# The causal mask of the row maxima: from VectorE's reduction into small products on TensorE

### Which function is being tuned?

```python
x = x + _L0_attn_ref(xn, ...) + _L0_ffn_ref(xn, ...)     # xn = layernorm(x)
xn = _layernorm(x, axis=-1)
# _L1_attn_ref, s = 2048, 16 heads, HEAD_DIM = 16
scores = jnp.einsum('bhqd,bhkd->bhqk', q, k)
causal = jnp.arange(s)[:, None] < jnp.arange(s)[None, :]
scores = jnp.where(causal, -jnp.inf, scores)
attn = jax.nn.softmax(scores / np.sqrt(HEAD_DIM).astype(np.float32), axis=-1)
ctx = jnp.einsum('bhqk,bhkd->bhqd', attn, v).transpose(0, 2, 1, 3).reshape(b, s, d)
x = x + ctx @ W_o_w.T + W_o_b + _L1_ffn_ref(xn, ...)
```

### Which lines change?

On the diagonal, the mask is added in PSUM. Each diagonal unit's score product now leaves its accumulation open, and two bf16 products (64 rows, 128 x 128) add it to the last 128 columns: a one-hot matrix times rows of 0 and -1e30, for the queries 0 to 63 and 64 to 127. The products of head `e` use the partitions of half `e`. The plan puts the second head's diagonal unit right after the first's; the mask products of both follow the second's score product, alternating between the halves, and only then are the two units signalled. VectorE takes a plain maximum of each unit; its junk output and the wait that went with it are gone. The mask comes by one DMA in float32 and is cast once to bf16 by a new step `mk`.

```diff
+        if b == NB - 1:
+            plan.insert(plan.index(("q", b, 0)), ("mk",))
...
-    return stage1_plan() + plan + [("into3",)] + loads[EARLY:] + first[1:] + plan3
+    plan = stage1_plan() + plan + [("into3",)] + loads[EARLY:] + first[1:] + plan3
+
+    twins = [s for s in plan if s[0] == "mx" and s[4] == s[1] and s[5] == 1]
+    alone = [s for s in plan if s not in twins]
+    both = []
+    for s in alone:
+        both.append(s)
+        if s[0] == "mx" and s[4] == s[1]:
+            both.append(s[:5] + (1,))
+    return both
...
-        cmask = sb("cmask", [P, BLK], F32, early, RIGHT)
-        junk = sb("junk", [P, 2, BLK], BF16, early, RIGHT)
+        mask_raw = sb("mask_raw", [P, 4, P], F32, early, RIGHT)
+        mask = sb("mask", [P, 4, P], BF16, early, RIGHT)
...
-                    pe.matmul(bank_of(step)[:, 0:w], qs[slot][rows, tiles(i)], k_stack(j, p)[rows, c * BLK:c * BLK + w],
-                              start=True, stop=True).then_inc(S["mx_done"], 1)
+                    mm = pe.matmul(bank_of(step)[:, 0:w], qs[slot][rows, tiles(i)],
+                                   k_stack(j, p)[rows, c * BLK:c * BLK + w], start=True, stop=c < j)
+                    if c < j:
+                        mm.then_inc(S["mx_done"], 1)
+                    elif e == 1:
+
+                        wait(pe, "mask_set", ("mk",))
+                        for half in range(2):
+                            for head in range(2):
+                                o = bank_of(("mx", j, p, i, c, head))
+                                rows = tiles(head, P // 2)
+                                mm = pe.matmul(o[:, w - P:w], mask[rows, half, :], mask[rows, 2 + half, :],
+                                               start=False, stop=half == 1)
+                                if half == 1:
+                                    mm.then_inc(S["mx_done"], 1)
...
+                elif kind == "mk":
+                    wait(dve, "o_gate", last("out"))
+                    dve.wait_ge(S["mask_in"], 16)
+                    dve.tensor_copy(mask[:], mask_raw[:]).then_inc(S["mask_set"], 1)
                 elif kind == "mx":
                     _, j, p, i, c, e = step
-                    units = at["mx_done", step] - 1
-                    scores = bank_of(step)
-                    if units == 0:
-                        dve.wait_ge(S["cmask_in"], 16)
-
-                        wait(dve, "o_gate", last("out"))
                     wait(dve, "mx_done", step)
                     to = mxp[:, (j * PAIRS + p) % 2, TPB * e + i, c:c + 1]
-                    if c < j:
-                        dve.tensor_reduce(to, scores[:], AX_X, ALU.max).then_inc(S["mx_red"], 1)
-                    else:
-                        w = (i + 1) * P
-                        if units >= 2:
-                            dve.wait_ge(S["mx_red"], units - 1)
-                        dve.tensor_tensor_reduce(junk[:, units % 2, 0:w], scores[:, 0:w], cmask[:, BLK - w:], 1.0, 0.0,
-                                                 ALU.add, ALU.max, to).then_inc(S["mx_red"], 1)
+                    w = BLK if c < j else (i + 1) * P
+                    dve.tensor_reduce(to, bank_of(step)[:, 0:w], AX_X, ALU.max).then_inc(S["mx_red"], 1)
```

More of the change, by code:

```diff
@@ L252, in whole_plan @@
             plan += take(len(head))
-    return stage1_plan() + plan + [("into3",)] + loads[EARLY:] + first[1:] + plan3
+    plan = stage1_plan() + plan + [("into3",)] + loads[EARLY:] + first[1:] + plan3
[7 more added lines that the diff above has]
+    return both
 SIGNALS3 = {
     "ld": [],
+    "mk": [("mask_set", 1)],
     "mx": [("mx_done", 1), ("mx_red", 1)],
@@ L399, in build @@
         names |= {"x_first", "x_rest", "z_bias_in", "qv_in", "gate_up_in", "down_in", "const_in", "mhalf_set",
-                  "small2_in", "large2_in", "vec2_in", "ones_set", "ones_stored", "vv_set", "cmask_in", "ident_in"}
+                  "small2_in", "large2_in", "vec2_in", "ones_set", "ones_stored", "vv_set", "mask_in", "ident_in"}
         names |= {f"staged{b}{which}" for b in range(NB) for which in range(2)}
@@ L553, in _ @@
                         wait(sp, "o_gate", last("out"))
-                        sp.dma_start(cmask[:], A["causal"]).then_inc(S["cmask_in"], 16)
+                        sp.dma_start(mask_raw[:], A["causal"]).then_inc(S["mask_in"], 16)
                     if s == NSTK - 1:
@@ L1318, in padded @@
         return np.pad(w, pad)
-    keys = np.arange(BLK)[None, :] - (BLK - P)
     lanes = np.arange(P)
@@ L1348 @@
         "head_mask": np.where(lanes[:, None] // DH == lanes[None, :] // DH, f32(0.5), f32(0.0)),
-        "causal": np.where(keys > lanes[:, None], f32(NEG), f32(0.0)),
+        "causal": np.tile(np.stack([(lanes[None, :] == half + lanes[:64, None]).astype(f32) for half in (0, 64)]
+                                   + [np.where(lanes[None, :] > half + lanes[:64, None], f32(NEG), f32(0.0))
+                                      for half in (0, 64)], 1), (2, 1, 1)),
     }
```

### Where does the old version spend its time?

How to read it: one execution, slowest core, us unless ns; L and a number is a source line. 1 busy time by engine, 2 the same in 40 slices (tenths; PEclk the granted TensorE clock), 3 DMA queues, 4 the chain that set the end, 5 groups by cost and what they waited for, 6 DMA issues and landing times.

```text
span 989.6 us, 17011 instructions
## 1 busy us (share of the span) xinstructions
PE 856.6 (87%) x5944; PEld 572.4 (58%) x5944; DVE 664.9 (67%) x1574; ACT 429.3 (43%) x624; POOL 237.2 (24%) x279
## 2 busy tenths in 40 slices
PE   3789989898758989887898999979999989999997
PEld 2568787787736878764654554435444445444444
DVE  5653847657577574756267588857888877878961
ACT  3331322323033232222243466535666655666775
POOL 3751725525144242422121011100101000000010
PEclk9799999899869999999768799959999979989999
DMA  9000000000121121231212112211212112111000
GB/s 307 2 0 2 0 2 0 1 1 1 57 93 65 64 82 61 93 123 57 80 56 76 36 61 63 61 33 55 63 37 69 56 41 63 42 42 42 1 2 23
DMA packets 26241, 49.81 MB, mean 50 GB/s; under 512 B 3312, under 2 KB 12272, under 8 KB 25376
## 3 DMA queue, kind: packets, MB, share of 16 engines
q1 hardware_dynamic: 26160, 48.72, 15.6%
HBM read 33.77 MB, written 14.81 MB: 49 GB/s over the span
## 4 chain that ended last, share of the span: by engine, by line
PE 59%; DVE 20%; issue 9%; ACT 4%; DMA 2%; POOL 2%; SPq 0%; DVEq 0%; ACTq 0%; POOLq 0%
PE bank L768 15%; PE bank L728 14%; PE bank L436 11%; PE pairB L436 5%; PE pairA L436 5%; DVE mxp L1165 5%; PE pairB L748 3%; PE pairA L748 2%; DMA qs<-mT 1%; PE bank L777 1%; DVE tg L1028 1%; DVE hr L1033 1%; DVE stat L940 1%; DVE xn L949 1%; DVE hr L1151 1%
## 5 line engine op out<-in xcount | busy, mean ns | idle before, releaser
L1165 DVE TENSOR_REDUCE mxp<-bank 128x1 f32<-128x512 f32 x384 | 243.3, 683 | 36.2 <-PE bank L728 35.1
L728 PE MATMUL bank<-ks,qs 48*128 48x512 f32 (+3 forms) x640 | 236.0, 438 | 34.2 <-DVE mxp L1165 12.8
L915 ACT ACTIVATE pr<-pairA 128x1024 f32<-128x1024 f32 (+1 forms) x160 | 150.3, 939 | 156.8 <-PE pairA L748 155.9
L728 PEld LDWEIGHTS bank<-ks,qs 48*128 48x128 f32 x640 | 112.4, 200 | 146.5 <-issue 137.4
L768 PE MATMUL bank<-pr,vv 128*32 128x256 f32 (+1 forms) x2304 | 181.1, 402 | 0.0
L1304 POOL TENSOR_SCALAR_AFFINE_SELECT pr<-pr 128x256 f32<-128x256 f32 x128 | 51.6, 408 | 459.7 <-ACT pr L915 459.4
L915 ACT ACTIVATE pr<-pairB 128x1024 f32<-128x1024 f32 (+2 forms) x160 | 136.0, 850 | 24.2 <-PE pairB L748 18.6
L1170 DVE CUSTOM_DVE_ANT_0 junk<-bank,cmask 128x128 bf16<-128x128 f32 (+3 forms) x256 | 117.4, 485 | 31.3 <-PE bank L728 30.3
L748 PE MATMUL pairA<-qs,ks 49*128 49x512 f32 (+1 forms) x320 | 106.5, 461 | 7.4 <-DMA qs<-mT 7.2
L768 PEld LDWEIGHTS bank<-pr,vv 128*32 128x32 f32 x2304 | 69.3, 115 | 71.9 <-issue 35.3
L748 PE MATMUL pairB<-qs,ks 49*128 49x512 f32 (+2 forms) x320 | 86.4, 402 | 3.4 <-ACT pr L915 2.5
(11 more groups left out here) (150 smaller groups left out, 1155.0 us busy)
## 6 DMA issues: line engine op xcount, KB each, us to landing
ks<-scr_k SPq DMA_DIRECT2D x16, 392.0 KB
scr_q<-qks SPq DMA_DIRECT2D x24, 256.0 KB
scr_k<-qks SPq DMA_DIRECT2D x24, 256.0 KB
qs<-scr_q SPq DMA_DIRECT2D x64, 96.0 KB
ks<-scr_k SPq DMA_DIRECT2D x16, 294.0 KB
ks<-scr_k SPq DMA_DIRECT2D x16, 196.0 KB
out_y<-yo SPq DMA_DIRECT2D x16, 128.0 KB, 1.7
ks<-scr_k SPq DMA_DIRECT2D x16, 98.0 KB
```

The costliest lines, as they stand in the source:

```text
L728: pe.matmul(bank_of(step)[:, 0:w], qs[slot][rows, tiles(i)], k_stack(j, p)[rows, c * BLK:c * BLK + w], start=True, stop=True).then_inc(S[" ...
L915: act.activation(pr[:, g % 4, :, off:], gu[g % 2][:, :, off:], ACT.Exp, scale=QK_SCALE)\
L1165: dve.tensor_reduce(to, scores[:], AX_X, ALU.max).then_inc(S["mx_red"], 1)
```

### How long did it take before?

| what | before |
|---|---|
| median of three runs | 989.78 us |
| the profiled execution, and its span | 991.33 us, 989.6 us |
| busy share of the span: TensorE, VectorE, ScalarE, GpSimd | 87%, 67%, 43%, 24% |
| chain that ended last: TensorE, VectorE | 59%, 20% |
| 650 to 750 us: TensorE, VectorE busy, granted clock | 91.61 us, 76.44 us, 0.92 |
| 750 to 850 us: the same | 92.16 us, 82.25 us, 0.95 |
| 850 to 989 us (139 us): the same | 126.12 us, 97.00 us, 0.98 |
| one masked maximum without its readout: shortest, median, longest | 277, 486, 693 ns |
| one plain maximum over 512 scores: the same | 678, 681, 693 ns |

### Did it help?

New time over old: 1.0221, so slower.

The kernel after takes 1011.0 us (median of four runs, 1008.02 to 1015.05), beside 989.12 us for the kernel before. The ratio is 1.0221, 95% interval 1.0175 to 1.0266: slower by 2.2%, or 21.9 us; whether the loss is above 2% the interval leaves open. Medians are of all runs, while a ratio and its interval leave out those in which the chip was in its slower state.

The account below looks back on a forecast made before the run. The prediction took TensorE as the leading engine, with VectorE almost level. It summed +19 us for mask products, -10 for VectorE and -5 for pairing to +4 us: 994 us, range 979 to 1010.

Parts of the forecast that it names:

- +19 us for the mask products: On TensorE, 512 small bf16 products cost 19 to 38 us, of which 13 to 25 us reach the end; +19 us.
- -10 us for VectorE: On VectorE, not the leading engine, a third to a half of 25 us saved counts: 8 to 12 us.
- -5 us for the pairing: On TensorE, both heads' diagonal score products side by side share time in opposite row halves: 5 us saved with the losses.
- the change puts both heads of every diagonal unit side by side; where they stood apart that saves up to 0.2 us, say 40 times: Score products on TensorE: two in opposite row halves take 0.40 us together, as one alone does; 5 us saved.
- both wait for two of three banks: Diagonal units of both heads wait for PSUM banks, and the first head's maximum starts later; no size given.
- VectorE's saving of 25 us of work: Diagonal maxima on VectorE: plain instead of masked saves 96 ns each, times 256, 25 us of work.
- a masked maximum costs 488 + 83 = 571 ns, a plain one 475 ns: VectorE's diagonal maxima: instruction plus readout against a plain maximum over the mean width of 320, saving 96 ns each.
- The rival named for the other side: Fully overlapping mask products and VectorE as true pace give 25 us less some 10, 975 us; over 2% faster 0.08.

### Why was the prediction wrong?

The forecast was 994 us with a range of 979 to 1010, from a sum of +19 us for the mask products, -10 us for VectorE and -5 us for the pairing. The kernel took 1011.0 us against 989.12 us, a ratio of 1.0221 (1.0175 to 1.0266).

**The main cause is the new order, and its sign was wrong.** The step that failed is "the change puts both heads of every diagonal unit side by side; where they stood apart that saves up to 0.2 us, say 40 times", with "both wait for two of three banks" beside it, which was named and put at nothing in the sum. With the mask products kept but the old order put back, each unit followed by its own two products, the kernel took 994.79 us, a ratio of 1.0048 (1.0008 to 1.0088). So the order brought some 16 of the 22 us, where the sum had -5 us.

The price of the order shows without any mask product too. Take the step from one pair of heads to the next in block 3, at full clock. With the second head's unit moved forward, as in the change, it takes 22.19 us against 21.48 us with the mask in VectorE's reduction, 22.21 us against 21.46 us with plain maxima and no mask, and 22.75 us against 22.10 us with the mask products. The first of these kernels took 1005.75 us in its fastest run. Pairing the other way, with the first head's unit moved back to the second's and the mask in VectorE's reduction, took 1010.66 us (ratio 1.0201, 1.0131 to 1.0271); but that order loses its time earlier, at half clock from 490 to 580 us, and says nothing of the wait described next.

The pairing seen in the rows was real: two products in opposite row halves do share the time. What was not looked up is what each unit stood beside before. In the old order the second head's unit of width 384 started 0.01 us ahead of the next pair of scores and ran along with them. Moved forward, it stands behind three units that VectorE still has to read and waits for a bank: 1.06 us from the first head's product to the value products, against 0.47 us. TensorE gets 0.46 of these 0.59 us back behind the value products. At width 512 the moved unit holds up the next scores, and 0.30 us are lost for good; widths 256 and 128 lose 0.21 us and nothing. That is 0.64 us of the 0.65 us between 22.75 and 22.10 us. In the chain of waits of such a step VectorE's maxima rose from 21.8% to 36.7%, for the same work. They were at 21.2% with the products in the old order, at 37.7% and 37.6% in the new order without mask products, and at 18.1% with products and the late pairing. The Trainium skill says in "TensorEngine Tiling (Array Packing)", Key Properties, that tiles at different positions can load weights and multiply in parallel. The trace agrees, for the unit and the scores that start at 933.20 and 933.21 us; what decides is who the neighbour was.

**Where it costs.** Longer steps at full clock are the smaller part of the 16 us. Between the old and the new order, both with mask products, a step differs by 11.06 - 10.86 = 0.20 us in block 1, 16.88 - 16.92 = -0.04 us in block 2 and 0.65 us in block 3. Eight steps of each would make 6.5 us, an estimate. Most of the rest goes with lower clock: the mean granted clock was 0.926 to 0.933 in the four runs of the kernel after and 0.931 to 0.946 in the ten with the old order. At the same mean of 0.933 a run of each took 1008.02 and 1000.98 us, 7.0 us apart.

By place, most of it is where block 3's maxima are taken, from the last pair of block 2 to the end. Pairing in block 3 alone took 1013.07 us, pairing in blocks 0 to 2 alone 1002.74 us (spread from 996.42 to 1013.39, so the size of that half stays open). In the profiles this part took 216.6 and 218.0 us in the two kernels with mask products and block 3 paired early, and 205.0 us in both with mask products where it was not. Of these 216.62 - 204.96 = 11.7 us, the five full steps of block 3 make 5 x 0.65 = 3.3 us. Against the kernel before, the step of 21.48 us grew by 0.62 us with the products in the old order and by 0.71 us with the new order alone; the sum of 1.33 us is near the 1.27 us measured for both.

**The other 8 of those 12 us lie at the turn into block 3, mostly with lower clock.** Here is the step of the last pair of block 2, after and with the products in the old order, and then some windows of 4 us inside it, again after and old order. The columns are window, length, busy time of TensorE, its weight loads, VectorE, ScalarE, GpSimd, granted clock, DMA.

```profile
789.68:817.04 27.36, 25.40 (x165) 12.58 (x165) 19.12 (x36) 11.54 (x14) 1.63 (x4) 0.70 0.17 53
```

```profile
788.94:810.42 21.48, 19.06 (x165) 10.28 (x166) 18.83 (x37) 11.55 (x15) 1.63 (x4) 1.00 0.18 54
```

```profile
794.00:798.00 4.00, 3.62 (x30) 1.65 (x29) 3.74 (x10) 1.99 (x3) 0.00 (x0) 1.00 0.00 0
798.00:802.00 4.00, 3.67 (x27) 1.76 (x29) 3.19 (x6) 2.04 (x2) 0.00 (x0) 0.80 0.00 0
802.00:806.00 4.00, 3.87 (x21) 1.80 (x23) 2.48 (x4) 2.10 (x3) 0.81 (x2) 0.50 0.00 0
```

```profile
794.00:798.00 4.00, 3.82 (x28) 1.75 (x28) 3.73 (x10) 1.96 (x3) 0.00 (x0) 1.00 0.00 0
...
802.00:806.00 4.00, 3.25 (x32) 1.89 (x31) 3.12 (x7) 1.70 (x4) 1.06 (x4) 1.00 0.00 1
```

In the kernel after the granted clock falls to 0.50 and stays there for some 20 us; with the old order and the same products it stays at 1.00. The step after this one took 31.16 us at a mean clock of 0.94, against 28.77 us at 1.00. With block 3 alone paired the first of the two steps ran at full clock and took 22.29 us, so of its 27.36 - 21.48 = 5.9 us the order itself makes about 0.8 us and the clock about 5.1 us, an estimate.

TensorE was busy for 3.62 of the 4 us ahead of the fall, and for 3.82 us in the same window of the kernel in which the clock did not fall. That the new order brings the falls is likely, and no run separates what in it does. Over this whole part the mean clock was 0.95, 0.95, 0.83 and 0.85 in the four kernels with block 3 paired early, and 0.96, 1.00, 0.97 and 1.00 in the four in the old order there, one profile each. Over whole runs on one chip, the two kernels with the new order and no mask products had a mean clock of 0.873 to 0.894 in six of eight runs; of 39 runs of three kernels in the old order on that chip, one was below 0.90. The Trainium skill ("TensorE: Matmul & The Clock Gate", A second HAM failure mode: psum-queue depth-cycling) tells of a kernel whose short idles between bursts, as it cycles through PSUM banks, make the clock swing. Such waits for a bank are in both orders here, 1.4 us in a step of block 3 after and 1.2 us in the old order; no run here separates it.

**VectorE's saving of 25 us of work was not there.** The step "a masked maximum costs 488 + 83 = 571 ns, a plain one 475 ns" added the durations of two instructions that overlap. By the main instruction alone the two forms are within 3 ns of each other at every width: 287, 420, 551 and 683 ns masked, 284, 418, 552 and 684 ns plain, for 128 to 512 columns. Before, a masked maximum over 512 columns and its readout, in the timeline of VectorE:

```profile
934.60 0.68 DVE L1170 CUSTOM_DVE_ANT_0 junk<-bank,cmask 128x512 bf16<-128x512 f32 x1
935.20 0.08 DVE L1170 DVE_READ_ACCUMULATOR2_ANT mxp<- 128x1 f32 x1
935.20 0.68 DVE L1170 CUSTOM_DVE_ANT_0 junk<-bank,cmask 128x512 bf16<-128x512 f32 x1
935.82 0.08 DVE L1170 DVE_READ_ACCUMULATOR2_ANT mxp<- 128x1 f32 x1
936.39 3.78 DVE L1165 TENSOR_REDUCE mxp<-bank 128x1 f32<-128x512 f32 x6 [0.28 <-PE bank L728]
```

From one masked maximum to the next are 0.60 us. Six plain ones take 3.78 us, the last of them 0.68 us, so from start to start are (3.78 - 0.68) / 5 = 0.62 us. The readout is hidden, and both forms cost the same. VectorE's busy time was 664.9 us before and 665.7 us after. Plain maxima alone, in the old order and without any mask, left the steps at full clock where they were (21.46 us against 21.48 in block 3), though the time was 0.9% lower (ratio 0.9913, interval 0.9867 to 0.9959). That difference is not explained by the work, and stays open. It is close to the -10 us of the sum, but not for the reason given there, so this is luck.

**The mask products were sized too high, within reason.** The sum had 19 us for them. Plain maxima with and without the products, in the old order, differ by 10.86 - 10.47 = 0.39 us a step in block 1, 16.92 - 16.61 = 0.31 in block 2 and 22.10 - 21.46 = 0.64 in block 3, for 16 products each: 19 to 40 ns a product, 10.7 us over the 24 steps of blocks 1 to 3. By the two ratios, 1.0048 / 0.9913, they cost 1.4% in all, 13 us. Counted in steps at full clock, they are a larger term than the order's 6.5 us. They did not lead past the range: in the old order the kernel with all of them took 994.79 us. That this is the forecast's 994 us is partly luck, as the sum without its pairing term gives 999 us, and its VectorE term had no work behind it.

**The rival named for the other side**, VectorE as the true pace with overlapping products, had VectorE's part half right: it does set the pace where the second unit waits for its bank, 0.59 us behind the first. It was then a loss.

### What carries over to other kernels?

Before two steps are moved together because they can share an engine, look up in the timeline what each of them shares it with now: here a unit that ran beside the next scores was moved ahead of 1.0 us of value products, in front of full banks, and the order cost some 16 us, the 512 products it was made for 13 us. Price a small instruction on VectorE by the time from start to start, not by adding durations. When a prediction names a wait, give it a term in the sum. When a change has several parts, test the reordering alone first, as it seems the free one.

### What did the hardware show that was not expected?

- A readout of VectorE's accumulator (83 ns by its row) cost nothing beside the reduction: masked maxima start 0.60 us apart at 512 columns, plain ones 0.62 us.
- A bf16 product of 64 rows by 128 columns has a row of 215 to 328 ns, but 16 of them lengthened a step by only 0.31 to 0.64 us.
- The same reordering hurt in different places according to its direction: moved forward, with the mask products, it cost 12 us from the last pair of block 2 on; moved back, with the mask in VectorE's reduction, it left that part at 202.5 us (207.5 us before, at a mean clock of 0.96 instead of 1.00) and cost its 2% ahead of it.
- The granted clock was at half for stretches of different length in kernels that differ only in order. With the mask in VectorE's reduction, the mean over the part from the last pair of block 2 on was 0.96 in the old order and 0.83 in the new one, one profile each, and the part took 207.5 us and 236.0 us.
